# A two-layer graph-attention kernel: the same operations in another order and on other engines

## The edit

The four tables, the bank tables and FINE change; no function does. The loads and products of the reference are the same. The steps on the late vectors (`turn_b`, `keep_late`, `spread_b`) come after the first graph's norm and turn. In GpSimd's table most scales, all clips and the norm go to ScalarE and VectorE, some low parts too, and `w_hi 1 1`, `o_hi 1`, `o_hi 3` come in. Graph 3 now hands over whole. Six more `keep_clock` steps (idle products that nothing reads) stand near the end, and the two there were stand first.

```diff
 TENSOR = {
-    "turn_a": (0,),
...
-    "turn_b": (4,),
...
-    "spread_b 0": (6,),
-    "turn_x": (7, 14, 37, 46),
...
-    "keep_clock 0": (135,),
-    "keep_clock 1": (136,),
+    "keep_clock 0": (0,),
+    "keep_clock 1": (1,),
+    "turn_a": (2,),
...
+    "turn_x": (7, 19, 28, 70),
+    "whole 0 1": (8,),
+    "whole 1 0": (9,),
+    "turn_b": (10,),
...
+    "spread_b 2": (12,),
...
+    "keep_clock 2": (128,),
+    "keep_clock 3": (131,),
+    "keep_clock 4": (132,),
+    "keep_clock 5": (139,),
+    "keep_clock 6": (141,),
+    "keep_clock 7": (142,),
 }
 VECTOR = {
     "keep_a": (0,),
-    "stats x": (1, 11, 20, 60),
-    "aggregate x": (2, 13, 31, 63),
-    "mean_and_var x": (3, 15, 33, 67),
-    "keep_late": (4,),
-    "norm_x": (5, 17, None, 71),
+    "stats x": (1, 14, 24, 79),
+    "aggregate x": (2, 16, 26, 84),
+    "mean_and_var x": (3, 18, 28, 103),
+    "fold_heads 1 0": (4,),
+    "norm_x": (5, 21, 37, 107),
...
+    "keep_late": (13,),
...
 }
 GPSIMD = {
-    "rsqrt x": (0, 2, 12, 20),
-    "w_lo 1 1": (1,),
-    "w_lo 0 1": (3,),
-    "w_lo 1 0": (4,),
-    "w_lo 0 0": (5,),
-    "scale h2": (6, None, None, None),
-    "scale h0": (7, 22, None, None),
-    "scale h1": (8, None, None, None),
-    "o_hi 2": (9,),
-    "o_lo 2": (10,),
-    "o_lo 1": (11,),
-    "split_lo h2": (13, None, None, None),
-    "norm_x": (None, None, 14, None),
-    "o_lo 0": (15,),
-    "o_lo 3": (16,),
-    "split_lo h0": (17, None, 27, None),
-    "split_b2": (18,),
-    "scale h3": (None, 19, None, None),
-    "scale merge": (21, None, None, None),
-    "clip h1": (None, 23, None, None),
-    "split_lo h3": (None, 24, None, None),
-    "clip h0": (None, 25, None, None),
-    "split_lo h1": (None, None, 26, None),
-    "rsqrt y": (28, 32, 34, 37),
-    "clip h3": (None, None, None, 29),
-    "residual": (None, 30, None, None),
-    "rsqrt x1": (31, 33, 35, 39),
-    "second_half": (36, 38, None, 40),
+    "rsqrt x": (0, 6, 7, 17),
+    "w_hi 1 1": (1,),
+    "w_lo 1 0": (2,),
+    "w_lo 1 1": (3,),
+    "w_lo 0 0": (4,),
+    "w_lo 0 1": (5,),
+    "o_hi 3": (8,),
+    "o_lo 0": (9,),
+    "o_hi 1": (10,),
+    "o_hi 2": (11,),
+    "split_lo h1": (12, 18, None, 21),
+    "o_lo 3": (13,),
+    "o_lo 1": (14,),
+    "split_lo h3": (15, None, None, None),
+    "split_b2": (16,),
+    "rsqrt y": (19, 22, 25, 27),
+    "residual": (None, None, 20, None),
+    "rsqrt x1": (23, 24, 26, 29),
+    "second_half": (None, None, 28, None),
 }
...
-FINE = (3,)
+FINE = ()
```

More of the change, by code:

```diff
@@ L34 @@
 TENSOR = {
-    "turn_a": (0,),
-    "spread_a 1": (1,),
-    "spread_a 0": (2,),
-    "spread_a 2": (3,),
-    "turn_b": (4,),
-    "spread_a 3": (5,),
-    "spread_b 0": (6,),
-    "turn_x": (7, 14, 37, 46),
[L43 to L80, removed]
@@ L81 @@
-    "keep_clock 0": (135,),
-    "keep_clock 1": (136,),
+    "keep_clock 0": (0,),
+    "keep_clock 1": (1,),
+    "turn_a": (2,),
+    "spread_a 3": (3,),
+    "spread_a 1": (4,),
+    "spread_a 2": (5,),
+    "spread_a 0": (6,),
+    "turn_x": (7, 19, 28, 70),
+    "whole 0 1": (8,),
+    "whole 1 0": (9,),
+    "turn_b": (10,),
+    "fcol": (11,),
+    "spread_b 2": (12,),
+    "row h1": (13, 36, 48, 80),
+    "row h0": (14, 34, 55, 79),
+    "row h2": (15, 32, 51, 84),
+    "whole 0 0": (16,),
@@ new lines @@
+    "row h3": (17, 33, 52, 78),
+    "spread_b 1": (18,),
+    "spread_b 0": (20,),
+    "turn h1": (21, 49, 59, 93),
+    "whole 1 1": (22,),
+    "attend h1": (23, 58, 63, 98),
+    "values 2": (None, 24, 42, 73),
+    "values 5": (None, 25, 43, 74),
+    "turn h2": (26, 46, 62, 92),
+    "turn h3": (27, 53, 64, 97),
+    "values 1": (None, 29, 44, 82),
+    "attend h3": (30, 61, 69, 102),
+    "turn h0": (31, 57, 67, 91),
+    "values 4": (None, 35, 50, 77),
+    "attend h2": (37, 54, 65, 96),
@@ new lines @@
+    "values 0": (None, 38, 45, 87),
+    "values 3": (None, 39, 41, 86),
+    "attend h0": (40, 66, 72, 99),
+    "merge 0": (47, 75, 89, 106),
+    "merge 1": (56, 76, 88, 105),
+    "row merge": (60, 85, 94, 109),
+    "turn merge": (68, 90, 100, 114),
+    "attend merge": (71, 95, 104, 116),
+    "ffn_up": (81, 101, 107, 122),
+    "ffn_down": (83, 103, 110, 123),
+    "turn_x1": (108, 113, 124, 133),
+    "last_values 1": (111, 118, 126, 136),
+    "last_values 0": (112, 119, 125, 135),
+    "row last": (115, 121, 129, 137),
@@ L83 @@
+    "turn last": (117, 127, 134, 140),
+    "attend last": (120, 130, 138, 143),
+    "keep_clock 2": (128,),
[4 more added lines that the diff above has]
+    "keep_clock 7": (142,),
 }
 SCALAR = {
[L85 to L144, removed]
+    "w_hi 0 0": (0,),
+    "w_hi 0 1": (1,),
+    "whole_x": (2,),
+    "w_hi 1 0": (3,),
+    "whole_keep 0 1": (4,),
+    "whole_keep 1 0": (5,),
@@ new lines @@
+    "scores h1": (6, 35, 58, 105),
+    "scores h2": (7, 31, 59, 108),
+    "exps h1": (8, 44, 63, 114),
+    "scores h0": (9, 32, 69, 100),
+    "exps h2": (10, 40, 62, 116),
+    "scores h3": (11, 34, 60, 101),
+    "turn_x": (None, 12, 25, 84),
+    "turn_hi h1": (13, 61, 70, 123),
+    "keep_b 0": (14,),
+    "exps h3": (15, 48, 66, 110),
+    "keep_b 1": (16,),
+    "whole_keep 1 1": (17,),
+    "exps h0": (18, 55, 72, 107),
+    "scale h3": (19, 57, None, None),
+    "elu_exps h1": (20, 74, 89, 128),
@@ new lines @@
+    "value_hi 5": (None, 21, 50, 93),
+    "value_hi 2": (None, 22, 49, 92),
+    "turn_hi h3": (23, 65, 78, 129),
+    "keep_b 2": (24,),
+    "clip h1": (26, None, 94, 131),
+    "scale h0": (27, None, 77, None),
+    "turn_hi h2": (28, 51, 73, 121),
+    "value_hi 1": (None, 29, 53, 106),
+    "turn_hi h0": (30, 75, 81, 126),
+    "value_hi 4": (None, 33, 68, 111),
+    "elu_exps h3": (36, 85, 95, 136),
+    "elu_exps h2": (37, 64, 90, 127),
+    "clip h3": (38, 87, None, None),
+    "value_hi 0": (None, 39, 52, 115),
@@ new lines @@
+    "clip h2": (41, None, 96, None),
+    "value_hi 3": (None, 42, 47, 112),
+    "elu_exps h0": (43, 80, 98, 130),
+    "scale h2": (None, 45, None, None),
+    "split_hi h2": (46, None, None, 138),
+    "scale h1": (None, 54, None, 117),
+    "merge_keep 0": (56, 97, 118, 142),
+    "merge_keep 1": (67, 104, 119, 141),
+    "scores merge": (71, 109, 122, 145),
+    "exps merge": (76, 113, 124, 146),
+    "scale merge": (79, None, None, None),
+    "turn_hi merge": (82, 120, 134, 150),
+    "split_hi h1": (None, 83, None, 135),
@@ L145 @@
+    "clip h0": (None, 86, 99, 132),
+    "split_hi h0": (None, 88, 102, 137),
+    "elu_exps merge": (91, 125, 140, 153),
+    "ffn_relu": (103, 133, 143, 159),
+    "split_hi h3": (None, None, None, 139),
+    "turn_x1": (144, 149, 161, 167),
+    "last_keep 1": (147, 157, 162, 170),
+    "last_keep 0": (148, 156, 164, 169),
+    "scores last": (151, 158, 165, 171),
+    "exps last": (152, 160, 166, 172),
+    "turn_hi last": (154, 163, 168, 173),
+    "clip merge": (None, None, None, 155),
 }
@@ L233 @@
-    "second_half": (None, None, 224, None),
+    "stats x": (1, 14, 24, 79),
[3 more added lines that the diff above has]
+    "norm_x": (5, 21, 37, 107),
+    "fold_heads 1 1": (6,),
+    "fold_heads 0 0": (7,),
+    "fold_heads 2 0": (8,),
+    "fold_heads 3 0": (9,),
+    "fold_heads 0 1": (10,),
+    "fold_heads 3 1": (11,),
+    "fold_heads 2 1": (12,),
+    "keep_late": (13,),
+    "fcol": (15,),
+    "make_mask 0": (17,),
+    "split_folds 0": (19,),
@@ new lines @@
+    "mask_and_min h1": (20, 52, 82, 135),
+    "mask_and_min h2": (22, 51, 81, 141),
+    "invert h1": (23, 69, 87, 148),
+    "scale h1": (25, None, 89, None),
+    "whole_keep 0 0": (27,),
+    "mask_and_min h3": (29, 55, 86, 132),
+    "invert h2": (30, 59, 85, 151),
+    "turn_x": (None, 31, 44, 111),
+    "mask_and_min h0": (32, 48, 92, 129),
+    "invert h3": (33, 73, 93, 142),
+    "fold_out 7": (34,),
+    "fold_out 1": (35,),
+    "scale h2": (36, None, 88, 152),
+    "fold_out 5": (38,),
@@ new lines @@
+    "invert h0": (39, 78, 98, 140),
+    "o_hi 0": (40,),
+    "fold_out 6": (41,),
+    "value_lo 2": (None, 42, 70, 118),
+    "value_lo 5": (None, 43, 71, 120),
+    "elus h1": (45, 104, 121, 171),
+    "fold_out 4": (46,),
+    "fold_out 0": (47,),
+    "fold_out 3": (49,),
+    "fold_out 2": (50,),
+    "split_folds 1": (53,),
+    "split_hi h1": (54, None, 128, None),
+    "value_lo 1": (None, 56, 77, 147),
+    "value_lo 4": (None, 57, 91, 154),
+    "elus h3": (58, 113, 125, 174),
+    "elus h2": (60, 106, 124, 170),
@@ new lines @@
+    "clip h0": (61, None, None, None),
+    "value_lo 0": (None, 62, 75, 155),
+    "elus h0": (63, 112, 127, 172),
+    "o_lo 2": (64,),
+    "split_hi h0": (65, None, None, None),
+    "split_lo h2": (66, 115, 136, 176),
+    "split_hi h3": (67, 114, 134, None),
+    "split_lo h0": (68, 116, 138, 175),
+    "value_lo 3": (None, 72, 74, 153),
+    "turn_lo h2": (None, 76, 97, 156),
+    "scale h0": (None, 80, None, 144),
+    "turn_lo h1": (None, 83, 94, 159),
+    "turn_lo h3": (None, 90, 105, 167),
@@ new lines @@
```

(145 more changed lines are left out.)

## The computation

```python
def gat(x, W, a, slope):                 # one head
    Wh = x @ W
    e = leaky(Wh @ a_first + (Wh @ a_second).T, slope)
    return softmax(where(adj > 0, e, NEG)) @ Wh
h = relu(layernorm(x))                   # x: 32 graphs, 256 nodes, 256 features, f32
h = concat([elu(gat(h, W_heads[i], a_heads[i], 0.01)) for i in range(4)])
out = elu(gat(h, W_out, a_out, 0.01))
y = relu(out @ w1 + b1) @ w2 + b2 + out
x = x + layernorm(y) * gamma + beta
h = relu(layernorm(x))
g = h @ W_last                           # 256 -> 128
x = x + concat([gat(h, W_last, a_last, 0.2), g])
```

## The kernel as it stood

| what | value |
|---|---|
| median of 3 runs | 160.47 us (160.14 to 169.17) |
| profiled execution, its own time | 160.68 us |
| its span, slowest core | 158.9 us |
| PE busy | 137.3 us (86%) |
| DVE busy | 126.8 us (80%) |
| ACT busy | 100.7 us (63%) |
| POOL busy | 51.5 us (32%), 63 instructions |
| granted TensorE clock of the slowest core | 1.0 |
| loads of W_heads | the first issued at 1.18 us, 6.7 us from issue to landing |

### One profiled run, no edit

One profiled execution on the slowest core, in us unless ns is written; L12 is line 12 of the kernel. 1 busy time (PEld: TensorE's weight loads), 2 busy tenths in 40 slices (PEclk: granted clock), 3 DMA queues, 4 the chain that ended last, 5 costly groups with the idle time before them and its releaser, 6 DMA issues. The chain is left out here.

```text
span 158.9 us, 3113 instructions; the slowest of 8 cores (157.6 to 158.9 us)
## 1 busy us (share of the span) xinstructions
PE 137.3 (86%) x896; PEld 120.8 (76%) x896; DVE 126.8 (80%) x436; ACT 100.7 (63%) x271; POOL 51.5 (32%) x63
## 2 busy tenths in 40 slices
PE   0749979897599999998979998999996999998882
PEld 0647557776498899997969997999985998876662
DVE  0338899999999999989769989938859958879731
ACT  1206569796728899997786985538921256658670
POOL 2101662799677305160220026000065111042110
PEclk9999999999999999999999999999999999999999
DMA  4998300000000000000000000000000000000122
GB/s 103 244 317 229 136 0 0 0 6 0 0 2 4 0 0 2 0 6 0 2 0 4 0 0 0 4 0 4 0 0 4 0 0 0 0 4 2 72 114 78
DMA packets 4220, 5.32 MB, mean 33 GB/s; under 512 B 334, under 2 KB 2668, under 8 KB 4204
## 3 DMA queue, kind: packets, MB, share of 16 engines
q1 hardware_dynamic: 4148, 5.12, 10.8%
q10 hardware_dynamic: 56, 0.01, 0.0%
HBM read 4.08 MB, written 1.05 MB: 32 GB/s over the span
## 5 line engine op out<-in xcount | busy, mean ns | idle before, releaser
L1345 PE MATMUL ps<-Wo_lo,cat_hi 128*128 128x258 f32 x64 | 18.6, 290 | 2.6 <-DVE cat_lo L1019 2.1
L898 ACT ACTIVATE work<-work,row_min_h 128x256 f32<-128x256 f32 x32 | 16.1, 510 | 4.6 <-DVE row_min_h L1176 4.4
L1176 DVE CUSTOM_DVE_ANT_0 work<-work,mask_first 128x256 f32<-128x256 f32 x40 | 17.6, 475 | 1.6 <-ACT work L890 1.6
L1345 PE MATMUL ps<-Wo_hi,cat_lo 128*128 128x258 f32 x64 | 18.1, 282 | 0.0
L1345 PE MATMUL ps<-Wo_hi,cat_hi 128*128 128x258 f32 x64 | 18.0, 282 | 0.0
L1403 PE MATMUL ps<-ident,work 128*128 128x128 f32 x96 | 15.5, 279 | 2.3 <-POOL work L799 0.8
L1202 DVE SCALAR_TENSOR_TENSOR work<-work,ps 128x512 f32<-128x512 f32 (+1 forms) x21 | 13.5, 655 | 4.2 <-POOL work L807 3.6
L807 POOL TENSOR_SCALAR work<-work 128x512 f32<-128x512 f32 x3 | 6.6, 2199 | 30.0 <-ACT work L925 30.0
L925 ACT ACTIVATE work<-ps 128x512 f32<-128x512 f32 (+1 forms) x21 | 11.8, 578 | 5.7 <-PE ps L1428 4.0
L890 ACT ACTIVATE work<-ps,fcol_heads 128x256 f32<-128x256 f32 x32 | 13.3, 483 | 3.0 <-PE ps L1393 3.0
L1403 PEld LDWEIGHTS ps<-ident,work 128*128 128x128 f32 x96 | 10.9, 140 | 5.3 <-POOL work L799 1.9
(11 more groups left out here) (149 smaller groups left out, 402.6 us busy)
## 6 DMA issues: line engine op xcount, KB each, us to landing
x_in<-in_x SPq DMA_DIRECT2D x4, 256.0 KB, 7.9
work<-in_L_gnn_W_heads SPq DMA_DIRECT2D x2, 512.0 KB, 6.7
work<-in_L_gnn_W_out SPq DMA_DIRECT2D x3, 256.0 KB, 7.9
out<-x SPq DMA_DIRECT2D x3, 256.0 KB, 2.0
adj_sb<-in_adj SPq DMA_DIRECT2D x1, 256.0 KB, 8.6
x<-in_L_gnn_W_out SPq DMA_DIRECT2D x1, 256.0 KB, 9.5
Wu<-in_L_gnn_w SPq DMA_DIRECT2D x1, 256.0 KB, 7.9
Wd<-in_L_gnn_w SPq DMA_DIRECT2D x1, 256.0 KB, 8.6
```

The lines of the kernel that those rows point to most:

```text
L898: nc.scalar.activation(probs[n][:, m, :], probs[n][:, m, :], ACT.Exp, scale=-1.0, bias=row_min[n][:, m:m + 1], accum_out=row_sum[n][:, m:m ...
L1176: nc.vector.tensor_tensor_reduce(probs[n][:, m, :], probs[n][:, m, :], mask[:, m, :], -1.0, 3e38, ALU.add, ALU.min, row_min[n][:, m:m + 1] ...
L1345: ins = nc.tensor.matmul(out_ap, l, r, start=first and i == 0, stop=final and i == 2)
```

## Forecast, written ahead of the run

Three stretches with different limits: a start behind VectorE's fixed order, a middle with VectorE full and stretched beside GpSimd, an end of hand-overs in graph 3. 160.47 - 1.3 - 2.5 + 0.4 = 157.07, say 157.0 us; range 154.2 to 160.3.

## On the chip

Change in run time: -3.2%.

The changed kernel takes 155.76 us (median of four runs, 154.3 to 156.31); the kernel before took 160.14, 160.47 and 161.32 us beside it, and a fourth run of it, the 169.17 us of the front table, in which a disturbance slowed the chip, is left out of the comparison. The ratio is 0.9682, with a 95% interval of 0.9587 to 0.9776: 3.2% faster, by 2.2 to 4.1%.

The account below looks back on a forecast made before the run.

Parts of the forecast that it names:

- the direction it gave the best chance: Whole kernel: faster by over 2%, chance 0.52, against 0.41 for within 2% and 0.07 for slower by over 2%.
- The start: First norm and turn: some 1.8 us earlier with one fold ahead, part held by second-pair weights and folds; 1.3 us gained.
- The middle: 20 to 130 us: scales, clips and low parts off GpSimd free VectorE and ScalarE from stretches and slow hand-overs; 2.5 us gained.
- The end: Graph 3: some five whole hand-overs at 0.2 us cost 1.0 us, less 0.6 us overlap or fewer instructions; 0.4 us lost.
- the unlucky case: Middle and end: added VectorE work reaches TensorE late, whole hand-overs cost 2 us at the end; no gain, 161.5 us.

## Looking back

### Why the prediction was right in its total and too small in its middle

The gain comes from the middle of the run. Between 20 and 130 us TensorE is idle for 2.7 us, where it was idle for 8.7. No part that was run alone gives that; the new sequence in which the four graphs take turns, the new division of the steps between the engines and the work taken off GpSimd give it together. With the start and ten steps off GpSimd put into the old kernel, TensorE was still idle for 7.8 us there and the kernel took 158.3 us. With the changed kernel's tables and graph 3 split in halves it took 153.45 us, TensorE idle for 2.8 us. The 4.8 us between these two runs belong to all that differs between them: the sequence in every table, the low and high parts that change engine, 21 steps that VectorE gives to ScalarE (VectorE is busy for 128.3 us in the one kernel and 119.2 in the other), the PSUM banks and the idle products. And the new tables do not work without the moves: with the same ten steps back on GpSimd the changed kernel took 163.5 us against 161.2 of the kernel before, as two clips and a scale stood on GpSimd for 4.9 us nearly in a row, and TensorE waited 2.7 us in one piece.

The prediction said 157.0 us, 154.2 to 160.3; the time is 155.76, and the direction it gave the best chance came. Its three terms, one by one:

**The start: 1.3 us forecast.** It was to come from the first norm no longer standing behind a copy that waits for a transfer. That mechanism is right: the norm was to come some 1.8 us earlier and came 1.7 us earlier in the mean of the eight cores, and the turn behind it 2.3. With the late vectors alone moved behind the first turn, the turn came 3.0 us earlier and the kernel took 159.2 us against 161.2, a gain of 2.0 us; put ahead again in the changed kernel, they cost 2.8 us (158.56 against 155.76), for a turn that came 4.7 us later in the mean. So a part is indeed held on the way, as the prediction allowed for, and the term was 0.7 us too small.

**The middle: 2.5 us forecast, from the work taken off GpSimd.** This is the step that fell short: it measured 5.7 us. The prediction read two facts rightly: VectorE is full while TensorE has gaps, and VectorE's instructions are longer beside GpSimd. Two norms took 2.44 us in the old kernel and take 0.73 in the changed one, and the folds into the late vectors went from 566 to 417 ns each. The Trainium skill ("Advanced Engine Details and Errata", VectorE Performance Modes, Mode Summary) says that VectorE's second SBUF port is shared with GpSimd, so that instructions which use two ports and GpSimd's hold each other up; these rows agree. The stretch reaches TensorE, too: in the old kernel with start and moves, TensorE's longest wait in the middle, 2.64 us, stood behind two folds that took 1.50 and 1.39 us instead of 0.42 beside GpSimd's low parts. But the ten scales, clips and norm moved to VectorE in the old order gave only 0.5 us (160.6 against 161.15), 0.9 us on top of the start; they are 20 more instructions on an engine that was full, and it went from 96.5 to 100.3 us of work in those 110 us. The rest needed the new sequence and the new division between VectorE and ScalarE. The diff showed both, in every table, and the prediction put no price on the sequence. How much of the 4.8 us is the sequence, how much the lighter VectorE and how much the low parts is not shown.

**The end: 0.4 us lost forecast, 2.3 measured.** The mechanism is right and the term is mis-sized. With graph 3 split in halves again the changed kernel took 153.45 us against 155.76; on one core the profile shows 0.8 us of it between the last residual and the last result (12.10 against 11.27 us) and 0.7 us ahead of that. The prediction took 0.2 us for each of five hand-overs and then took 0.6 us off for overlap or fewer instructions; the runs show no such refund. It set 2 us as the loss of the unlucky case, which is what came.

So the middle, 2.5 us forecast, measured 0.9 for the moves (2.9 for start and moves together, less 2.0) and 4.8 for the rest, 5.7 us in all; the end was too cheap by 1.9 us, and the errors cancelled in large part. That the total came so near is luck to that extent. The sum by measured terms is 161.2 less 2.9 for start and moves, less 4.8, plus 2.3 for the end: 155.8; the 4.8 is a difference, so that the sum closes is no proof of it, and what stands for it is TensorE's idle time in the middle. The changed kernel's own ratio is known to about 1% either way, and each term that is a difference to it carries that. The span of the median core, in the mean of each kernel's runs, is steadier and says the same: 158.5 us before, 156.7 with the start alone, 155.2 with start and moves, 151.1 changed, 149.2 changed with halves, 159.3 changed with the ten steps on GpSimd.

One more amount stands in neither. In three of the four runs of the changed kernel one core, each time another (4, 0 and 6), had a span of 153.4 to 153.6 us while the median core had 151.0 to 151.5; in the fourth run no core stood apart, and the time was 154.3 us. In the profiled run that core's first eight whole products took 6.66 us, while on five of the others they took 3.67. The metric is the slowest core, so this takes some 1.5 us of the gain, an estimate from the 155.8 and the 154.3 us.

Open: the six added idle products and the remaining steps that changed engine were not run by themselves, and neither was the new sequence with the old division of steps. What makes one core's first products slow is not known either.

### What to carry to other kernels

When two engines are near full, ask of every gap of the first whether another stream could have filled it, as well as how to speed up what it waits for: here ten faster steps in the old order were worth 0.5 us, and a new order with a new division of the steps 4.8 more. Price an order and the placement of its slow steps together, since the same ten steps cost half a microsecond in the old order and 7.7 in the new, and put steps of one engine in the order in which they become ready. At the end of a run, where there is nothing left to interleave, try the halves: here they were worth 1.5 to 2.6 us.
